# AdaLN block and quantised gated FFN: first stage with gate weights first, down and up of a sample in a row, last sample in halves

### What is the reference?

```python
z = relu(x @ down_w[ids] + down_b[ids])            # 256 -> 128
y = x + z @ up_w[ids] + up_b[ids]                  # 128 -> 256
c = (y - mean(y)) * rsqrt(var(y) + 1e-5) * ln_g[ids] + ln_b[ids]
c = act_qdq(c)                                     # scale = max(abs(c)) / 32767 over ALL samples
up, gate = act_qdq(c @ deq(w_up).T), act_qdq(c @ deq(w_gate).T)   # deq: 4 bit, blocks of 32
...
gate = act_qdq(gate * fixed_qdq_u16(sigmoid(gate)))
out = x + act_qdq(gate * up) @ deq(w_down).T
```

### Which lines change?

The gate weights are loaded by ScalarE's queue right behind the first sample's turned input, and VectorE does their three steps before sample 0's residual add. TensorE does down and up of a sample in a row, with the transposes of the sample two back between them. The columns of biases are made in two parts, the first with only what the first relu needs. The last sample's statistics, normalisation, transposes and scaling go in two halves, the transposes of the halves through banks of their own; VectorE takes over one normalisation and one scaling of its second half. The last samples' turns and the turn of the gate weights stand in another order, and the filler matmuls that the source calls keep_clock have other counts.

```diff
-    WARM = (7, 10, 10, 5, 9, 4)
+    WARM_Z = 2
+    WARM = (10, 8, 8, 5, 9, 4)
...
+    STAT_PARTS = [(t, t, 0, Q) for t in range(T - 1)] + [(T - 1, T - 1, 0, Q // 2), (T - 1, T, Q // 2, Q)]
+    HS = S // 2
...
+        def last_c(half, c):
+            return ps[:, YB + 2 + c, 0:HS] if half else ps[:, YB + 1, HS * c:HS * (c + 1)]
...
-                for m, (after, w) in enumerate(((1, w_gate), (T - 2, w_up), (T - 1, w_down))):
+                for m, after, w in ((1, T - 2, w_up), (2, T - 1, w_down)):
                     if t == after:
...
-            for t in range(T):
-                pool.wait_ge(var_ok, t + 1)
-                pool.tensor_tensor(rstd[:, t % 2, :], rstd[:, t % 2, :], half_neg[:, :], ALU.pow).then_inc(pow_ok, 1)
...
+            for t, n, lo, hi in STAT_PARTS:
+                pool.wait_ge(var_ok, n + 1)
+                pool.tensor_tensor(rstd[:, t % 2, lo:hi], rstd[:, t % 2, lo:hi], half_neg[:, lo:hi], ALU.pow).then_inc(pow_ok, 1)
...
             act.dma_start(xT[0], x_turned[0]).then_inc(xT_in[0], 16)
+            act.dma_start(*weight_rows(0, w_gate)).then_inc(wnat_in[0], 16)
...
             relu_z(0)
-            for t in range(T):
-                if t + 1 < T:
-                    relu_z(t + 1)
+            act.wait_ge(pcol_ps, 2)
+            act.activation(pcols[:, 1:NPC, :], ps[:, 6, 0:(NPC - 1) * T].rearrange("p (n t) -> p n t", t=T), ACT.Copy)\
+                .then_inc(pcol_sb, 1)
+            act.wait_ge(pcol_sb, 2)
+            for t in range(1, T - 1):
+                relu_z(t)
                 if t >= 2:
                     scale_c(t - 2)
-                if t >= 1:
-                    normalise(t - 1, range(Q))
+                normalise(t - 1)
+            relu_z(T - 1)
+            scale_c(T - 3)
+            normalise(T - 2)
+            normalise(T - 1)
+            normalise(T, [Q // 2])
             scale_c(T - 2)
-            normalise(T - 1, range(Q // 2))
-            scale_c(T - 1)
+            scale_last(0, range(HC))
+            scale_last(1, range(1))
...
+            for step in range(3):
+                gate_weights(step)
+            for t in range(T - 1):
...
-                gate_weights(t - 1)
-                if t >= 3:
+                if 3 <= t < T - 2:
                     take_cmax(t - 3)
...
+            for half in range(2):
+                dve.wait_ge(y_ps, T + half)
+                dve.wait_ge(xb_ok, T)
+                dve.wait_ge(yn_ok, T - 2)
+                dve.tensor_tensor(ys[s][:, 2 * H * half:2 * H * (half + 1)], ps[:, YB + 2 * s + half, :],
+                                  xb[s][:, 2 * H * half:2 * H * (half + 1)], ALU.add).then_inc(y_sb, 1)
+                dve.wait_ge(y_sb, T + half)
+                statistics(T - 1 + half)
+            take_cmax(T - 4)
+            normalise_last()
+            take_cmax(T - 3)
...
+            dve.tensor_scalar(ubuf[:, o:o + HS], last_c(1, 1), pcols[:, 2, T - 1:T], pcols[:, 2 + HC, T - 1:T], ALU.mult, ALU.add)\
+                .then_inc(c2_sb, 1)
+            take_cmax(T - 2)
...
-            pe.wait_ge(prow_in, 48)
+            pe.wait_ge(brow_in, 16)
             pe.wait_ge(hot_ok, 1)
...
+            columns(0, 1, 7)
             project_down(0)
-            for t in range(T):
-                if t + 1 < T:
-                    project_down(t + 1)
-                if t >= 2:
-                    if t == 2:
-                        pe.wait_ge(pcol_sb, 1)
+            keep_clock(WARM_Z)
+            project_up(0)
+            pe.wait_ge(prow_in, 32)
+            columns(1, NPC, 6)
+            for t in range(1, T):
+                project_down(t)
+                if t == 2:
+                    pe.wait_ge(pcol_sb, 2)
+                if 2 <= t < T - 1:
                     transpose_y(t - 2)
                 project_up(t)
-            transpose_y(T - 2)
+            transpose_y(T - 3)
...
             turn_weight(0, 0, IC * HC, 0).then_inc(wT_ps, 1)
-            keep_clock(WARM[1], bank=3)
-            transpose_y(T - 1)
-            keep_clock(WARM[2], bank=3)
+            pe.wait_ge(c_sb, HC * (T - 2))
+            keep_clock(WARM[1])
+            transpose_y(T - 2)
+            transpose_last(0)
+            transpose_last(1)
+            pe.wait_ge(c_sb, HC * (T - 1))
+            keep_clock(WARM[2])
```

More of the change, by code:

```diff
@@ L193, in adaln_ffn_kernel @@
         ends = [sum(len(pieces_of(i)) for i in range(t + 1)) for t in range(T)]
-        ids_in, prow_in = sem("ids_in"), sem("prow_in")
+        ids_in, brow_in, prow_in = sem("ids_in"), sem("brow_in"), sem("prow_in")
         x_in = [sem(f"x_in{t}") for t in range(T)]
@@ L207, in adaln_ffn_kernel @@
         xb_ok, stat_ok, mv_ok, var_ok, rstd_ok, yn_ok = (sem(n) for n in ("xb_ok", "stat_ok", "mv_ok", "var_ok", "rstd_ok", "yn_ok"))
-        c_ps, c_sb, cmax_ok = sem("c_ps"), sem("c_sb"), sem("cmax_ok")
+        c_ps, c_sb, c2_sb, cmax_ok = sem("c_ps"), sem("c_sb"), sem("c2_sb"), sem("cmax_ok")
         wamax_ok, wscale_ok, wwhole_ok, wint_ok, wdeq_ok, wT_ps, wT_sb = (
@@ L251, in adaln_ffn_kernel, with weight_rows @@
         block = ctx.enter_context(nc.Block())
+        def weight_rows(m, w):
+            return (wnat[m].rearrange("p (c k) -> p c k", k=w.shape[1]), w.rearrange("(c p) k -> p c k", p=P))
         @block.sync
@@ L256, in _ @@
             sp.dma_start(ids[:, :], profile.rearrange("(a t) -> a t", a=1).to_broadcast([NPROF, T])).then_inc(ids_in, 16)
-            sp.dma_start(prows[:, 0:K], down_b).then_inc(prow_in, 16)
+            sp.dma_start(prows[:, 0:K], down_b).then_inc(brow_in, 16)
             sp.dma_start(prows[:, K:K + H], ln_g).then_inc(prow_in, 16)
@@ L269, in _ @@
                     sp.dma_start(xT[t + 1], x_turned[t + 1]).then_inc(xT_in[t + 1], 16)
-                for m, (after, w) in enumerate(((1, w_gate), (T - 2, w_up), (T - 1, w_down))):
+                for m, after, w in ((1, T - 2, w_up), (2, T - 1, w_down)):
                     if t == after:
-                        sp.dma_start(wnat[m].rearrange("p (c k) -> p c k", k=w.shape[1]),
-                                     w.rearrange("(c p) k -> p c k", p=P)).then_inc(wnat_in[m], 16)
+                        sp.dma_start(*weight_rows(m, w)).then_inc(wnat_in[m], 16)
             for n in range(KEEP):
@@ L339, in _ @@
             add_bias(1)
-            for t in range(T):
-                pool.wait_ge(var_ok, t + 1)
-                pool.tensor_tensor(rstd[:, t % 2, :], rstd[:, t % 2, :], half_neg[:, :], ALU.pow).then_inc(pow_ok, 1)
-                pool.wait_ge(pow_ok, t + 1)
-                pool.tensor_tensor(nmr[:, t % 2, :], nmean[:, t % 2, :], rstd[:, t % 2, :], ALU.mult).then_inc(rstd_ok, 1)
+            for t, n, lo, hi in STAT_PARTS:
+                pool.wait_ge(var_ok, n + 1)
+                pool.tensor_tensor(rstd[:, t % 2, lo:hi], rstd[:, t % 2, lo:hi], half_neg[:, lo:hi], ALU.pow).then_inc(pow_ok, 1)
+                pool.wait_ge(pow_ok, n + 1)
+                pool.tensor_tensor(nmr[:, t % 2, lo:hi], nmean[:, t % 2, lo:hi], rstd[:, t % 2, lo:hi], ALU.mult).then_inc(rstd_ok, 1)
                 if t + 2 < T:
@@ L418, in scale_c, with scale_last, normalise @@
                                    scale=pcols[:, 1 + c, t:t + 1], bias=pcols[:, 1 + HC + c, t:t + 1]).then_inc(c_sb, 1)
-            def normalise(t, blocks):
-                act.wait_ge(rstd_ok, t + 1)
+            def scale_last(half, chunks):
+                t = T - 1
+                act.wait_ge(c_ps, T + half)
+                for c in chunks:
+                    o = TE * t + S * c + HS * half
+                    act.activation(ubuf[:, o:o + HS], last_c(half, c), ACT.Identity,
+                                   scale=pcols[:, 1 + c, t:t + 1], bias=pcols[:, 1 + HC + c, t:t + 1]).then_inc(c_sb, 1)
+            def normalise(n, blocks=None):
+                t, _, lo, hi = STAT_PARTS[n]
+                act.wait_ge(rstd_ok, n + 1)
                 if t >= 2:
                     act.wait_ge(c_ps, t - 1)
-                for q in blocks:
+                for q in blocks or range(lo, hi):
                     ins = act.activation(yn[t % 2][:, H * q:H * (q + 1)], ys[t % 2][:, H * q:H * (q + 1)], ACT.Identity,
@@ L433, in _ @@
             act.wait_ge(pcol_ps, 1)
-            act.activation(pcols[:, :, :], ps[:, 7, 0:NPC * T].rearrange("p (n t) -> p n t", t=T), ACT.Copy).then_inc(pcol_sb, 1)
+            act.activation(pcols[:, 0, :], ps[:, 7, 0:T], ACT.Copy).then_inc(pcol_sb, 1)
             act.wait_ge(pcol_sb, 1)
             relu_z(0)
-            for t in range(T):
-                if t + 1 < T:
-                    relu_z(t + 1)
+            act.wait_ge(pcol_ps, 2)
[4 more added lines that the diff above has]
+                relu_z(t)
                 if t >= 2:
                     scale_c(t - 2)
-                if t >= 1:
-                    normalise(t - 1, range(Q))
+                normalise(t - 1)
[4 more added lines that the diff above has]
+            normalise(T, [Q // 2])
```

(91 more changed lines are left out.)

### What did one profiled run look like?

How to read it: one execution, slowest core, us unless ns; L and a number is a source line. 1 busy time by engine, 2 the same in 40 slices (tenths; PEclk the granted TensorE clock), 3 DMA queues, 4 the chain that set the end, 5 groups by cost and what they waited for, 6 DMA issues and landing times.

```text
span 365.0 us, 3009 instructions
## 1 busy us (share of the span) xinstructions
PE 313.6 (86%) x894; PEld 160.8 (44%) x894; DVE 259.3 (71%) x321; ACT 187.6 (51%) x180; POOL 113.7 (31%) x66
## 2 busy tenths in 40 slices
PE   7587777899999999999999999930047999999997
PEld 5353656844444444444444444410034444444445
DVE  0179789699996656669999989989999644555111
ACT  2054686323223342419999979799976312333300
POOL 0555772006920000023307207999760000000000
PEclk9899698999999999999999999985566999999999
DMA  6999600000000000003224400056730033333211
GB/s 175 355 383 380 236 0 1 2 0 0 0 0 0 0 2 0 0 0 149 89 108 172 172 2 1 0 202 222 266 115 0 2 115 116 115 115 115 102 70 59
DMA packets 12733, 35.05 MB, mean 96 GB/s; under 512 B 1176, under 2 KB 7088, under 8 KB 11952
## 3 DMA queue, kind: packets, MB, share of 16 engines
q1 hardware_dynamic: 12576, 34.37, 25.8%
q10 hardware_dynamic: 144, 0.52, 0.5%
HBM read 24.40 MB, written 10.49 MB: 96 GB/s over the span
## 4 chain that ended last, share of the span: by engine, by line
PE 71%; DVE 12%; POOL 8%; issue 3%; ACT 3%; DMA 1%; SPq 1%; POOLq 0%; DVEq 0%; ACTq 0%
PE ps L952 40%; PE ps L999 20%; POOL gbuf L381 6%; PE ps L1016 3%; DVE gint L805 3%; DVE wuT L805 2%; PE ps L879 2%; PE ps L892 2%; DVE gbuf L662 2%; DMA gbuf<-in_L_cond_down_w 1%; ACT gbuf L426 1%; PE ps L869 1%; PE ps L922 1%; DVE gbuf L653 1%; POOL ubuf L342 1%
## 5 line engine op out<-in xcount | busy, mean ns | idle before, releaser
L952 PE MATMUL ps<-ubuf,gbuf 128*128 128x512 f32 (+1 forms) x192 | 83.1, 592 | 0.7 <-DVE ubuf L689 0.7
L952 PE MATMUL ps<-ubuf,wuT 128*128 (+1 forms) x192 | 83.2, 593 | 0.0
L999 PE MATMUL ps<-ubuf,wdT 128*128 128x512 f32 x168 | 74.7, 608 | 1.6 <-ACT ubuf L556 1.6
L952 PEld LDWEIGHTS ps<-ubuf,wuT 128*128 128x128 f32 x192 | 36.2, 190 | 45.3 <-issue 45.3
L952 PEld LDWEIGHTS ps<-ubuf,gbuf 128*128 128x128 f32 x192 | 36.1, 190 | 44.9 <-issue 44.4
L461 ACT ACTIVATE gbuf<-ps 128x1024 f32 (+1 forms) x24 | 24.6, 1023 | 60.8 <-PE ps L952 60.8
L999 PEld LDWEIGHTS ps<-ubuf,wdT 128*128 128x128 f32 x168 | 32.8, 196 | 42.9 <-issue 42.2
L578 DVE TENSOR_REDUCE mx<-gbuf (+1 forms) x24 | 28.7, 1213 | 20.5 <-ACT gbuf L461 20.5
L858 PE MATMUL ps<-ident 128*128 128x128 f32 x90 | 14.5, 327 | 28.2 <-DVE mx L805 26.6
L578 DVE TENSOR_REDUCE mx<-ubuf 128x1 f32<-128x1024 f32 (+1 forms) x31 | 35.2, 1178 | 3.0 <-ACT ubuf L417 2.7
L827 DVE SCALAR_TENSOR_TENSOR gbuf<-ps,sc,gbuf 128x1024 f32<-128x1024 f32 x7 | 9.0, 1284 | 39.5 <-PE ps L999 39.5
(11 more groups left out here) (96 smaller groups left out, 417.6 us busy)
## 6 DMA issues: line engine op xcount, KB each, us to landing
up_spill<-ubuf SPq DMA_DIRECT2D x4, 1536.0 KB, 5.0
gbuf<-in_x SPq DMA_DIRECT2D x8, 512.0 KB, 8.7
gbuf<-in_x_turned SPq DMA_DIRECT2D x8, 512.0 KB, 3.8
ubuf<-in_x_turned SPq DMA_DIRECT2D x7, 512.0 KB, 9.6
out<-gbuf SPq DMA_DIRECT2D x7, 512.0 KB, 2.9
ubuf<-up_spill SPq DMA_DIRECT2D x2, 1536.0 KB, 8.5
gbuf<-up_spill SPq DMA_DIRECT2D x4, 768.0 KB, 5.2
gbuf<-in_L_cond_down_w SPq DMA_DIRECT2D x8, 128.0 KB, 8.6
```

What stands on the lines that cost most here:

```text
L952: ins = pe.matmul(ps[:, j, :], wT[:, I * c + P * j:I * c + P * (j + 1)], ubuf[:, bass.ds(TE * position + S * c, S)], start=c == 0, stop=c ...
L999: ins = pe.matmul(ps[:, 2 * s + c, :], wdT[:, H * j + P * c:H * j + P * (c + 1)], oq32[s][:, S * j:S * (j + 1)], start=j == 0, stop=j == I ...
```

### How long did it take before?

| what | value |
|---|---|
| median of 3 runs | 363.93 us (363.43 to 366.87) |
| the profiled execution | 366.78 us, its span 365.0 us |
| busy, TensorE / VectorE / ScalarE / GpSimd | 313.6 / 259.3 / 187.6 / 113.7 us |
| share of the chain that ended last: TensorE / VectorE / GpSimd | 71% / 12% / 8% |
| start of the gate projection (line 952) | 71.86 us |

### What was predicted before the run?

Before the gate projection at 71.86 us the bound was taken as a two-sample loop passing through VectorE, GpSimd, ScalarE and TensorE, not the loads. Terms of 6.4, 2.3 and 1.3 sum to 10.0, less 1.5: 355.4 us, range 351.5 to 360.0.

### Did it help?

New time over old: 0.9751, so faster.

The changed kernel takes 356.25 us (median of four runs, 355.42 to 357.18) against 364.09 us for the kernel before beside it (363.43 to 366.87). The ratio is 0.9751, 95% interval 0.9705 to 0.9797: faster by 2.5%. Now and then a run of a kernel is one or two per cent slower as a whole; the ratios leave such runs out.

The account below looks back on a forecast made before the run.

Parts of the forecast that it names:

- Term one: Two-sample loop, sample 0's to sample 7's residual add: moving the gate weights' steps to the front saves 6.4 us.
- Term two: Start of the loop: sample 0's add, no longer waiting for sample 1's down projection, starts at 15 against 17.33, 2.3 us.
- Term three: Last add to gate projection, 14.5 us: halves overlap, but VectorE has three whole maxima to catch up with; 1.3 us saved.
- the 1.5 us taken off: Deduction from the 10.0 us sum for the less hidden relu between down and up and early loads pushed back.
- The way to the other side: Late gate weights start sample 0 some 5 us later, exposed relu adds 0.7 a sample: about 367 us; slower, chance 0.05.

### Why the prediction came out right, and where its reasons did not

**The outcome and its main cause.** Forecast were 355.4 us, in a range of 351.5 to 360.0; measured were 356.25, a gain of 7.84 us by the medians. The main cause is that the eight samples pass through the first stage faster, because VectorE's gate-weight steps no longer stand inside the loop over two samples: with the load of the weights early in both, moving these steps alone from between the samples to the front lowered the time from 363.26 to 358.12 us (ratios to the kernel before 0.9933 and 0.9797, with intervals that do not touch), and the six steps from sample 1's to sample 7's residual add from 34.02 to 29.75 us. Part of this runs through TensorE's clock, which fell twice with the steps between the samples and not with the steps first. In the profiles the projection starts 11.31 us earlier (71.86 to 60.55): sample 1's add comes 3.36 us earlier, the six steps take 28.02 instead of 34.48 us, 6.46 less, and the end of the stage is 1.49 us shorter.

**It is not the only way to that gain.** Down and up of a sample in a row, alone, brought the kernel to 359.02 us with the weight steps left between the samples (ratio 0.9845, interval 0.9766 to 0.9925; two runs near 356.6 us and two near 361.5). The gains overlap and do not add: 7 us for the weights alone, 6.4 for the order alone, 7.84 together with the rest. Putting the weights back into the changed kernel cost 0.6 us, the old order 0.9 and the old treatment of the last sample 1.6: no single part of the finished kernel carries the gain. For the weights the reason is a trade that the profiles show: with the samples in a row the weights put back between them cost 3.72 us over six steps, but at the front they hold sample 1's add back by 2.06 us.

**Term one: 6.4 us for weight steps out of the loop.** Right in direction and near in size: the seven steps, from sample 0's to sample 7's add, went from 40.07 to 32.56 us, 7.5 us, and with only the weights' load and steps moved to 33.19. The pace that the forecast took from one pair, 9.62 us for two samples, is that of the changed kernel, whose adds of samples 2 and 4 start at 24.70 and 34.31 us. But the term put all of it down to the weight steps' own delay, and that is too much. In the two kernels that differ only in the place of the weight steps, the six steps differ by 4.27 us. In the kernel before with TensorE's idle time filled the six steps took 32.41 us at the full clock, 2.66 more than with the weight steps first; so about 1.6 of the 4.27 are clock (an estimate across three kernels). One part of the delay is GpSimd's power, 2.46 us beside a VectorE weight step and 1.02 without one, 1.44 us each time in two samples. The clock's part shows in one place: with the steps between the samples TensorE stood idle for 3.31 us at a stretch, and the up projection behind it took 3.42 us instead of 1.89. The Trainium skill, page SBUF — State Buffer, section "SBUF: two separate sides", says that VectorE and GpSimd share a port pair: where VectorE's operation needs it, as one with two inputs in SBUF does against a GpSimd operation that reads SBUF, whichever starts first holds it for the whole instruction and the other blocks. The trace agrees, and the one that starts second waits: in the changed kernel VectorE's last weight step started 0.11 us behind a GpSimd add and took 3.86 us; with the weights first and nothing else changed the same step came 0.54 us ahead of that add, took 1.76 us, and the add 3.42 instead of 2.35.

```profile
11.24 3.86 DVE L656 TENSOR_TENSOR ubuf<-gint,gbuf 128x1536 f32<-128x1536 int16 x1
11.13 2.35 POOL L329 TENSOR_TENSOR gbuf<-gbuf 128x1024 f32<-128x1024 f32 x1 [9.54 <-DMA gbuf<-in_L_cond_up_b]
```
```profile
10.86 1.76 DVE L631 TENSOR_TENSOR ubuf<-gint,gbuf 128x1536 f32<-128x1536 int16 x1
11.40 3.42 POOL L320 TENSOR_TENSOR gbuf<-gbuf 128x1024 f32<-128x1024 f32 x1 [9.81 <-DMA gbuf<-in_L_cond_up_b]
```

(The first two lines are the changed kernel, the others the kernel before with the weights first.)

**Term two: sample 0 starts at 15 us, 2.3 earlier.** Right, 15.02. Its parts have opposite signs: the order alone brought sample 0's add to 13.11 us, the weights alone left it at 17.27, and together they give 15.02, since VectorE, which works in order, finishes the weight steps only then.

**Term three: 1.3 us at the end from the halves of the last sample.** The size was right (14.46 to 12.97 us from the last sample's first add to the projection, 1.49 us), the reason wrong. With the last sample treated as before but TensorE at the full clock, this stretch took 12.79 us in four kernels, so the halves shortened it by nothing. What it lost in the profile before was clock: the turn of the gate weights, the same twelve transposes, took 2.49 us before and 1.47 us after.

```profile
61.48 2.49 PE L922 MATMUL ps<-ident,ubuf 128*128 128x128 f32 x12
```
```profile
49.11 1.47 PE L979 MATMUL ps<-ident,ubuf 128*128 128x128 f32 x12
```

(The first line is the kernel before, the second the changed one, both from the timeline.) The new treatment helps elsewhere: sample 7's add follows sample 6's by 3.29 us instead of 4.26, as no transposes stand ahead of its up projection. In the projection's start it is worth 0.75 us (61.30 with the old treatment, 60.55), together with the split of the bias columns and the filler counts, which that kernel also took back.

**The step that failed: the 1.5 us taken off.** They were for the relu between down and up and for early loads pushed back. The order with the exposed relu was no cost at all but a gain of 6.4 us by itself; in the changed kernel TensorE waited 0.49, 0.93 and 0.82 us in its place at three samples, and at the others the transposes filled it. The sum by the profiles came to 11.3 us, more than the 10.0 of the three terms, and the medians show 7.84: what had to be taken off was, for the most part, that the profiled execution before was 2.85 us longer than the median. That the forecast came within 0.9 us of the measured time is luck in this: the deduction stood in for a reason that the prediction did not have.

**What the prediction left out: the granted clock.** It fell three times in the profile before and not at all after, and no term had it. Filling TensorE's idle time in the kernel before, with nothing else changed, took away all three drops, though a new one came at 18 to 24 us. In that profile, with the weight steps still between the samples, the way from sample 1's add to the projection is 3.74 us shorter than before (2.07 in the six steps, 1.67 behind them); in the changed kernel it is 7.95 us shorter. So by the profiles nearly half of what is won behind sample 1's add is clock. Three observations speak against it as the main cause. The filled kernel as a whole won only 2 us (363.46 us, ratio 0.9923, interval 0.9896 to 0.9950), since sample 1's add came no earlier, at 23.52 us. With the old order of down and up the changed kernel has a drop at 12 to 16 us and still takes 357.19 us. And at about the same mean granted clock of the whole run, which does not say where it fell, the gain stands: runs of the kernel before at 0.948 took 363.62 to 365.07 us, runs of the changed one at 0.947 took 355.42 to 357.18. The drops are only in part a consequence of the weight steps: the first followed a wait for a load, the second the long waits around the weight steps, and ahead of the third TensorE stood idle for 2.20 us with the weight steps in either place, so why it is gone stays open. How many of the 7.84 us are clock stays open too, since a stretch's clock is known only for profiled runs. That the clock has two levels depending on recent activity is what the Trainium skill says, page Trainium Architecture — The Big Picture, section "What this means for kernel authors"; the rows here agree, twelve transposes in 2.49 and in 1.47 us, and the drops each followed 2.2 to 4.2 us of idle TensorE.

**The way to the other side.** Weights landing late and VectorE starting sample 0 about 5 us later did not happen: the load took 5.76 us, to 6.92 us, in a stretch where the DMA engines had room.

**A theory that fell on the way.** In the kernel before sample 1's up projection stood in TensorE's order behind sample 2's down projection; the engine was idle for 1.91 us ahead of that, and the loads it needed had been issued behind the 768 KB of gate weights. Moving only the load took that wait away, and sample 1's add came at 20.68 us instead of 22.92; but the time fell only to 363.26 us (ratio 0.9933, interval 0.9893 to 0.9973). The wait was real and its loss was mostly taken up by the loop behind it.

### What carries over to other kernels?

In a loop that passes through four engines, side work on one of them delays the whole loop although no engine is busy throughout: it puts off that engine's turn, lengthens a neighbour's operation at the same memory port, and the idle time that follows can lower TensorE's clock. Put it ahead of the loop, but charge it there for the start it delays; two remedies for one loop do not add up, so undo each part in the finished kernel as well as trying it alone. And before a sum is built on a profile, compare the profiled execution's time with the median: here they differed by 2.85 us, a third of the gain.

### What did the runs show of the hardware?

- TensorE's mean granted clock differs from run to run of one kernel, and the time goes with it, though not closely. Of thirteen runs of the kernel before in one session, six with a mean granted clock of 0.934 to 0.939 took 365.95 to 366.66 us, and seven with 0.943 to 0.948 took 363.98 to 364.84; but in the two sessions after it runs at 0.944 took 364.29 to 366.60.
- The column of the granted clock can miss a slow start. Sample 0's four down matmuls took 1.98 us in the kernel before and 3.57 us in the changed one, in a stretch for which both profiles read 1.00. That this was the lower level is inferred from the durations alone.
- The same idle time does not always lower it. Ahead of the transposes of sample 6 TensorE stood idle for 2.20 us in the kernel before, and the twelve transposes of the gate weights behind them took 2.49 us; with 2.19 us idle at the same place in the changed kernel with the old treatment of the last sample they took 1.47 us.
- A small operation can wait far longer than it works: VectorE's scale of 48 elements took 2.04 us beside a GpSimd add and 0.19 us alone, GpSimd's power of 4 elements 2.46 us beside a VectorE operation and 1.02 us alone.
- One filler call with two single-precision 128x128 operands is two records of about 0.12 us each (26 calls, 52 records, 6.15 us): a filler's length has to be read from a trace before it is fitted into idle time.
